# V of each batch formed with the weights held and turned afterwards, a ring of four for the weight chunks, and one written-out list for each engine behind the last scores, in a transformer layer on one core

## The chip, the core and the metric

The kernel runs on one core of a Trainium2 chip. A core has five engines that run side by side, each with a list of its own that it works through strictly in order: TensorE (PE; its weight loads are shown apart as PEld), VectorE (DVE), ScalarE (ACT), GpSimd (POOL) and SyncE (SP), which here only issues DMAs. They wait for one another with semaphores. The metric is the device time of one execution in microseconds (us).

## What is computed

```python
x = L0_attn_x                                   # (4, 256, 512), fp32
x = layernorm(x + attn(x, w_qkv, w_o))          # 32 heads of 16, 8 KV groups, rotary, causal softmax
x = layernorm(x + ffn(x, ...))
# ffn:
base = x @ W_base.T + b_base
gate = softmax(x @ W_gate.T)                    # 8 experts
thr  = sigmoid(x @ W_thr + b_thr) / 8
w    = relu(gate - thr);  w = w / sum(w)        # a sum of 0 counts as 1
moe  = einsum('ner,ne,eor->no', h, w, B_w) * 2  # h = x @ A_w, rank 16
return base + moe
```

## The kernel before, in words

**Units and steps.** Batch b (0 to 3) and KV group g (0 to 7) make a unit u = 8b + g, 32 in all. The program is a loop over steps j. In step j, PE forms the scores of unit j in three pieces (`scores`, L486 and L489, into the PSUM banks `score0` and `score1`), of which DVE takes the row maxima (`maximum`, L877); the transposed scores of unit j-4 (`scores_t`, L509 and L511, into `st0` and `st1`), of which ACT takes the exponentials (`exps`, L660) and POOL cuts off the part above the diagonal (`mask`, L1209); and probabilities times values of unit j-5 (`values`, L531, into `o_ps`). Each second step DVE reads a pair of units out of `o_ps` and divides (`read_values` L894, `normalize` L899 to L906), ACT and POOL split the result into a high and a low part (`attn_high` L669, `attn_low` L1215).

**Dense work.** All dense products are made of three matmuls of split fp32 (`three`, L392 to L394: high by high, low by high, high by low). Each product is cut into quarters, and the table `PLAN` says which quarters stand early and which late (behind the bar) in a step: q = qkv (`q20.1` is quarter 1 of part 0 of batch 2; part 2 holds K and V), w = attention output, y = turning the normalised rows, a = adapter and gate products, f = base FFN, h = turning the weighted adapter rows, m = adapter output. Each engine's list is built from the same table, so when PE's quarter moves to another step, the work that empties its bank moves too.

**QKV.** A part of qkv leaves PSUM in pieces: ACT copies the halves swapped (`swapped`, L649 and L650), DVE multiplies by cosines (`roped_cos`, L862), POOL by sines and adds (L1184, L1188, L1194), ACT and POOL split into three bf16 parts (`split_first` L727, `split_second` L731, L1201), and DMAs lay them out in `q_aug` and `k_aug`. V of a batch is the last two quarters of part 2: tokens on the partitions, x as the held operand, 24 matmuls with 128 columns, and one ACT copy into `v_one` (`value_copy`, L634).

**Weights.** The matrices wo, wb, ag, bw arrive in ten chunks through a ring of three slots (`raw`); SP issues a chunk in the step before the one in which ACT and DVE split it (`high` L616, L836).

**LayerNorm.** For a row tile, DVE adds the residual (L933) and takes the statistics (L939, L940), POOL makes the reciprocal deviation (`inverse_deviation`, L1220 to L1222), ACT normalises (L700), and PE turns the result (L547), which ACT and DVE split (L680, L917). For the FFN's residual POOL adds the bias row (`add_bias`, L1227). The statistics lie in buffers of two tiles, so the third LayerNorm waits for the first.

**The end.** The scores end in step 31. Steps 32 to 36 go on with `scores_t`, `values` and dense quarters, and the rest is one long entry, 37.

Of the kernel before, what the change touches and what calls it, by code (L numbers as in the profile page):

```python
# [14 lines left out]
P = 128  # L15
# [9 lines left out]
EPS = 1e-5  # L25
# [37 lines left out]
SPLIT_STEP = {(1, 0): 0, (1, 1): 1, (1, 2): 2, (2, 0): 6, (2, 1): 8, (2, 2): 8, (3, 0): 14, (3, 1): 15, (3, 2): 19}  # L63
# [3 lines left out]
KINDS = {"q": "qkv", "w": "wo", "y": "yT", "a": "adapt", "f": "ffn", "h": "hT", "m": "moe"}  # L67
X_TOK_STEP = (11, 17, 25, 33)


def build(nc, xT, x, wqkv, wo, wb, ag, bw, bbase, bthr, tab, out):
    ctx = ExitStack()
    with ctx:
# [73 lines left out]
        raw_in = [sem(f"raw_in{i}") for i in range(3)]  # L147
# [9 lines left out]
        v_step = sem("v_step")  # L157
# [27 lines left out]
        ACC, TURN = ("qkv", "wo", "adapt", "ffn"), ("max", "yT", "hT")  # L185

        def pieces(j, late):

            found = []
            for word in PLAN.get(j, "|").split("|")[late].split():  # L190
                name, _, q = word.partition(".")
                found.append(((KINDS[name[0]], int(name[1]), int(name[2])), int(q) if q else None))
            return found
# [8 lines left out]
        def dense_of(j):  # L202

            return [task for late in (False, True) for task, q in pieces(j, late) if q == 3]
# [15 lines left out]
        steady = [t for t in begun if t not in (("qkv", 0, 2), ("qkv", 1, 2)) and t[:2] not in (("ffn", 2), ("wo", 3), ("adapt", 3), ("ffn", 3))]  # L220
# [3 lines left out]
        tail = [("wo", 3, 0), ("wo", 3, 1), ("ffn", 2, 0), ("ffn", 2, 1), ("adapt", 3, 0), ("ffn", 3, 0), ("ffn", 3, 1)]  # L224
        for i, t in enumerate(tail):
            banks[t] = (*score, *accs)[i % 4]
# [24 lines left out]
        def held(n):  # L251

            if n < first_chunks:
                place = (raw[:, 0:2 * S], raw[:, 2 * S:4 * S], raw[:, 4 * S:8 * S], x_tok[:, :, :].rearrange("p t d -> p (t d)"))[n]
                return place.rearrange("p (k n) -> p k n", n=S)
            return raw[:, slot(n) * QKV:slot(n) * QKV + chunks[n][1]]

        def slot(n):
            return (n - first_chunks) % 3
# [4 lines left out]
        def arrived(n):  # L264
            return 16 if n < first_chunks else 16 * ((n - first_chunks) // 3 + 1)
# [6 lines left out]


# [11 lines left out]
        def _(sp):  # L285
            def load_chunk(n):
                if n >= first_chunks:
                    sp.wait_ge(raw_lo, max(n - 2, first_chunks))
# [55 lines left out]
            def store(b, t):  # L344
                sp.wait_ge(ln_done, nth(("ffn", b, t), LN) + 1)
                sp.dma_start(out[b][:, t, :], s_of(b)[:, t, :]).then_inc(stored[t], 16)

            for j in range(STEPS):
                for n in chunk_step:
                    if chunk_step[n] == j + 1:  # L350
                        load_chunk(n)
                for b in range(B):
# [20 lines left out]
            for kind, b, t in dense_of(STEPS - 1) + dense_of(STEPS):  # L373
                if kind == "ffn" and (b, t) != (B - 1, 1):
                    store(b, t)
            sp.wait_ge(last_done, 1)
            sp.dma_start(out[B - 1][:, 1, 0:S], s_of(B - 1)[:, 1, 0:S]).then_inc(stored[1], 16)
# [5 lines left out]
        def _(pe):  # L383
# [12 lines left out]
            def bank_free(task):  # L396

                owner = last_user(task)
                if owner is None:
                    if task in tail:  # L400
                        pe.wait_ge(score_free, 3 * UNITS)
# [5 lines left out]
            def dense_quarter(task, q):  # L407
# [6 lines left out]
                if kind == "qkv":  # L414
# [31 lines left out]
                else:  # L446
# [871 lines left out]
```

## Time and profile before

| | |
|---|---|
| time, median of 3 runs | 223.17 us (223.17 to 223.58) |
| the profiled execution's own time | 223.77 us |
| its span, first to last instruction in the profile | 221.7 us |
| granted clock of TensorE, mean | 0.997 of full speed |
| busy: PE, PEld, DVE, ACT, POOL | 207.5, 156.8, 173.5, 121.0, 119.3 us |
| chain that ended last, by engine | PE 74%, DVE 15%, ACT 4%, issue 3%, DMA 2%, POOL 1% |

The profiled execution is one run; 223.77 - 221.7 = 2.07 us of its time lie outside the span. Shares of busy time are means over stages that have different limits. In a row of the timeline the first number is the start in us from the start of the span, the second the time that the row covers, then engine, line, operation, and output<-inputs; a number in brackets is the time for which the engine had been idle just before, with what ended the wait. Matmuls overlap, so the time from the start of one to the start of the next, and not the second number, says what a matmul costs PE.

### The profile page before, as it was taken

What the parts mean: (1) busy time and instruction counts of PE and PEld (TensorE: products, weight loads), DVE (VectorE), ACT (ScalarE), POOL (GpSimd) and SP (SyncE); (2) the same over time, 40 slices, a digit from 0 to 9 for tenths busy, and PEclk for the clock granted to TensorE, in tenths of its full rate; (3) what the DMA queues carried; (4) which work ended last, traced back from release to release, by engine and by line L of the source; (5) the groups of instructions that cost most, each with busy time, mean ns of one, the idle gap of its engine ahead of it and who ended that gap; (6) DMA issues with size and microseconds to landing.
All of it is one profiled execution on the core that took longest, in us unless ns stands there. A gap on an engine that the chain in (4) does not pass through costs nothing.

```text
span 221.7 us, 5043 instructions
## 1 busy us (share of the span) xinstructions
PE 207.5 (94%) x1930; PEld 156.8 (71%) x1930; DVE 173.5 (78%) x356; ACT 121.0 (55%) x237; POOL 119.3 (54%) x181
## 2 busy tenths in 40 slices
PE   6999999999999989999999999999999999978990
PEld 6899989877677656677776666777666566756860
DVE  6798578989698998897878979697979655674664
ACT  4675616984968474666555543465634667313321
POOL 5000148895899686676863254774424379323412
PEclk9999999999999999999999999999999999999998
DMA  5937920884120944011005902011000031100112
GB/s 199 364 102 192 275 80 4 231 218 151 33 70 4 281 111 110 2 35 65 6 0 132 223 8 73 26 49 50 3 3 2 2 98 49 47 0 3 47 47 95
DMA packets 14823, 19.35 MB, mean 87 GB/s; under 512 B 2512, under 2 KB 8144, under 8 KB 14800
## 3 DMA queue, kind: packets, MB, share of 16 engines
q1 hardware_dynamic: 14224, 18.71, 28.7%
q10 hardware_dynamic: 576, 0.33, 0.5%
q8 instruction: 15, 0.25, 0.5%
q14 instruction: 8, 0.07, 0.1%
HBM read 8.93 MB, written 2.10 MB: 50 GB/s over the span
## 4 chain that ended last, share of the span: by engine, by line
PE 74%; DVE 15%; ACT 4%; issue 3%; DMA 2%; POOL 1%; POOLq 0%; DVEq 0%; ACTq 0%
PE acc L392 12%; PE acc L394 10%; PE acc L393 10%; PE o_ps L531 10%; PE score L486 8%; PE score L489 5%; PE st L511 5%; DVE neg_max L877 3%; PE st L509 3%; DVE stats L939 2%; DMA xT_raw<-in_xT 2%; DVE o_turn L901 1%; PE turn L547 1%; DVE o_turn L894 1%; PE turn L539 1%
## 5 line engine op out<-in xcount | busy, mean ns | idle before, releaser
L877 DVE TENSOR_REDUCE neg_max<-score 128x2 f32<-128x512 f32 (+1 forms) x96 | 62.2, 675 | 17.7 <-PE score L489 17.4
L660 ACT ACTIVATE prob<-st 128x512 f32<-128x512 f32 x96 | 53.7, 594 | 35.4 <-PE st L511 32.9
L1209 POOL TENSOR_SCALAR_AFFINE_SELECT prob<-prob 128x512 f32<-128x512 f32 x64 | 40.8, 648 | 34.4 <-ACT prob L660 33.7
L486 PE MATMUL score<-k_aug,q_aug 96*128 96x128 bf16 (+1 forms) x256 | 44.2, 248 | 1.5 <-DVE neg_max L877 1.3
L489 PE MATMUL score<-mask_b,ident_b 128*128 128x128 bf16 x256 | 41.9, 219 | 0.0
L486 PEld LDWEIGHTS score<-k_aug,q_aug 96*128 96x128 bf16 x256 | 25.1, 98 | 10.5 <-DVE neg_max L877 3.5
L531 PE MATMUL o_ps<-prob,v_one 128*32 128x128 f32 (+1 forms) x512 | 27.4, 332 | 0.4 <-POOL prob L1209 0.4
L489 PEld LDWEIGHTS score<-mask_b,ident_b 128*128 128x128 bf16 x256 | 25.2, 98 | 3.4
L531 PEld LDWEIGHTS o_ps<-prob,v_one 128*32 128x32 f32 x512 | 13.4, 109 | 15.0 <-issue 8.6
L511 PE MATMUL st<-q_aug,k_aug 98*128 98x512 bf16 x64 | 19.4, 384 | 0.0
L1184 POOL TENSOR_TENSOR swapped<-swapped,tables 128x512 f32<-128x512 f32 (+1 forms) x8 | 8.6, 1076 | 15.7 <-ACT swapped L650 15.6
L1215 POOL TENSOR_TENSOR aT_lo<-attn,aT_hi 128x256 fp32r<-128x256 f32 x16 | 11.7, 734 | 8.2 <-ACT aT_hi L669 8.0
L1220 POOL TENSOR_SCALAR var_eps<-mean_var 128x1 f32<-128x1 f32 x15 | 3.6, 240 | 20.5 <-DVE mean_var L940 19.9
L894 DVE STREAM_TRANSPOSE o_turn<-o_ps 128x512 f32<-128x512 f32 x16 | 11.1, 695 | 2.4 <-PE o_ps L531 2.4
L509 PE MATMUL st<-q_aug,k_aug 98*128 98x512 bf16 x32 | 12.2, 382 | 0.7 <-ACT prob L660 0.6
L1188 POOL TENSOR_TENSOR qk<-roped_cos,swapped 128x512 f32<-128x512 f32 (+1 forms) x8 | 9.9, 1236 | 4.4 <-DVE roped_cos L862 3.9
L392 PE MATMUL acc<-xT_hi,wq_hi 128*128 128x256 f32 x36 | 11.1, 307 | 0.4 <-DVE wq_lo L836 0.3
L392 PE MATMUL acc<-wo_hi,aT_hi 128*128 128x512 f32 x24 | 11.3, 472 | 0.0
L1201 POOL TENSOR_TENSOR part<-qk,part 128x512 bf16<-128x512 f32 (+1 forms) x9 | 10.4, 1160 | 1.3 <-ACT part L731 1.3
L1194 POOL TENSOR_TENSOR qk<-qk,part 128x512 f32<-128x512 f32 (+1 forms) x9 | 9.6, 1075 | 2.3 <-ACT part L727 2.3
L901 DVE TENSOR_TENSOR o_turn<-o_turn,o_inv 128x256 f32<-128x256 f32 x16 | 10.1, 632 | 0.5
L394 PE MATMUL acc<-xT_hi,wq_lo 128*128 128x256 f32 x36 | 10.0, 279 | 0.0
(241 smaller groups left out, 542.4 us busy)
## 6 DMA issues: line engine op xcount, KB each, us to landing
q_aug<-part SPq DMA_DIRECT2D x21, 256.0 KB, 3.5
x_tok<-in_x SPq DMA_DIRECT2D x4, 512.0 KB, 4.2
xT_raw<-in_xT SPq DMA_DIRECT2D x3, 512.0 KB, 4.8
k_aug<-part SPq DMA_DIRECT2D x21, 64.0 KB, 3.0
raw<-in_wo SPq DMA_DIRECT2D x4, 256.0 KB, 5.1
raw<-in_wb SPq DMA_DIRECT2D x4, 256.0 KB, 3.9
out<-raw SPq DMA_DIRECT2D x4, 256.0 KB, 2.1
q_aug<-part SPq DMA_DIRECT2D x6, 128.0 KB, 2.3
```

What stands on the lines that cost most here:

```text
L392: pe.matmul(dst, a_hi, b_hi, start=first, stop=False)
L393: pe.matmul(dst, a_hi, b_lo, start=False, stop=False)
L394: return pe.matmul(dst, a_lo, b_hi, start=False, stop=last)
L486: pe.matmul(score[use % 2][:, i * width:(i + 1) * width], q[0:ROWS, R * g + r, t * P:(t + 1) * P], k[0:ROWS, g, 0:width], start=True, stop ...
L489: last = pe.matmul(score[use % 2][:, (i + 1) * width - P:(i + 1) * width], ident_b[:, :], mask_b[:, :], start=False, stop=True)
L509: last = pe.matmul(st[use % 2][:, :], k[:, g, P:S], q[:, R * g:R * g + R, P:S], start=True, stop=True)
L511: last = pe.matmul(st[use % 2][:, :], k[:, g, 0:P], q[:, R * g + 2 * n:R * g + 2 * n + 2, :], start=True, stop=True)
L531: last = pe.matmul(o_ps[QUAD * r:QUAD * (r + 1), odd * S + kb * P:(odd + 1) * S], v_one[:, b % V_RING, kb, g, :], (late if kb else early)[ ...
L660: act.activation(prob[:, i, n * 512:(n + 1) * 512], st[use % 2][:, :], ACT.Exp, scale=SCALE).then_inc(exp_done, 1)
L877: dve.tensor_reduce(neg_max[:, n % 2, at:at + heads, t], score[use % 2][:, :].rearrange("p (h k) -> p h k", h=heads), AX.X, ALU.max, negat ...
L894: dve.transpose(o_turn[:, :, :, :].rearrange("p o k c -> p (o k c)"), o_ps[:, :]).then_inc(o_read, 1)
L1209: pool.affine_select(out=v, in_=v, compare_op=ALU.is_ge, fill=0.0, base=0, pattern=[[0, R], [1, P]], channel_multiplier=-1).then_inc(maske ...
```

## The change

**V.** The two V quarters of a batch now hold the weights and stream x: 12 matmuls with 256 columns give V with its features on the partitions. ACT copies this to `vT` (half of `swapped`; for batch 0 a part of `prob`), PE turns it with two transposes (the new tasks `v00`, `v10`, `v20`, `v30` of the plan, in steps 1, 3, 9 and 21), and ACT copies it into `v_one`.

**The plan of steps 0 to 9.** Three quarters of part 2 of batch 1 are done ahead of step 0 instead of two, and the following qkv quarters are shifted. ACT and POOL do `split_second` of the step before ahead of emptying a qkv bank instead of behind it.

**Weights.** Four slots of smaller size, issued two steps ahead.

**Statistics.** Four buffers instead of two; in steps 16 and 26 DVE takes the statistics behind the third maximum of the step instead of ahead of the second.

**The end.** Steps stop at 32. Behind them each engine has a list that is written out. PE's: the rest of `scores_t` (S) of units 29 to 31 stands between quarters of wo of batch 3, then `values` (V), and the dense rest. The last banks are chosen by hand (`after_maxima`, `after_exps`, `after_values`). Batch 3 keeps its LayerNorm rows in `v_one`, `swapped` and `roped_cos`. The adapter outputs of batch 2 (`m20`, `m21`) are apart from their FFN quarters too.

On DVE, in steps 1 to 3, the list before was this (`score` rows are maxima, a pair of units ends with the two `m_part` rows; the cosine row `roped_cos<-st0` empties part 2 of batch 1):

```order
L877 TENSOR_REDUCE neg_max<-score1 128x2 [waits score_full]
L877 TENSOR_REDUCE neg_max<-score0 128x4 [waits score_full]
L877 TENSOR_REDUCE neg_max<-score1 128x2 [waits score_full]
L888 CAST m_part0<-turn 16x128 [waits turn_full]
L889 TENSOR_TENSOR m_part1<-turn,m_part0 16x128 [waits dve_chain]
L877 TENSOR_REDUCE neg_max<-score0 128x2 [waits score_full]
L862 TENSOR_TENSOR roped_cos<-st0,tables 128x256 [waits swap_done,v_step,rope_done,acc_full]
```

In the changed kernel DVE has there:

```order
L943 TENSOR_REDUCE neg_max<-score1 128x2 [waits score_full]
L928 TENSOR_TENSOR roped_cos<-st0,tables 128x256 [waits swap_done,vT_done,rope_done,acc_full]
L943 TENSOR_REDUCE neg_max<-score0 128x4 [waits score_full]
L943 TENSOR_REDUCE neg_max<-score1 128x2 [waits score_full]
L954 CAST m_part0<-turn 16x128 [waits turn_full]
L955 TENSOR_TENSOR m_part1<-turn,m_part0 16x128 [waits dve_chain]
L943 TENSOR_REDUCE neg_max<-score0 128x2 [waits score_full]
```

The cosine row has moved up past three maxima and the pair's `m_part` rows; the maximum behind it is the first of unit 2.

On PE, behind the last FFN quarter of step 32, the list before went on with `scores_t` of unit 29, `values` of unit 28 and the FFN of batch 1 (`wb` rows):

```order
L511 MATMUL st1<-q_aug1,k_aug1 128x512 [waits exp_done]
L511 MATMUL st0<-q_aug1,k_aug1 128x512 [waits exp_done]
L531 MATMUL o_ps<-prob,v_one 32x256 [waits o_read,masked]
L531 MATMUL o_ps<-prob,v_one 32x256 x3
L531 MATMUL o_ps<-prob,v_one 32x128 x4
L509 MATMUL st1<-q_aug1,k_aug1 128x512 [waits exp_done]
L547 MATMUL turn<-ident,raw 128x128 [waits ln_done,turn_free]
```

Now wo of batch 3 (`wo` rows) stands there in place of the values:

```order
L538 MATMUL st1<-q_aug1,k_aug1 128x512 [waits exp_done]
L538 MATMUL st0<-q_aug1,k_aug1 128x512 [waits exp_done]
L415 MATMUL score0<-wo_hi,aT_hi 128x512 [waits attn_lo,score_free]
L416 MATMUL score0<-wo_lo,aT_hi 128x512
L417 MATMUL score0<-wo_hi,aT_lo 128x512
L536 MATMUL st1<-q_aug1,k_aug1 128x512 [waits exp_done]
L415 MATMUL score0<-wo_hi,aT_hi 128x512 [waits attn_lo]
```

The values of units 28 and 29 follow behind all of unit 31's `scores_t` but the last, those of units 30 and 31 behind that one.

On POOL the list behind step 32 is now this (`raw<-raw,b_row` is `add_bias`; the `AFFINE_SELECT` rows are the masks of units 29, 30 and 31):

```order
L1310 TENSOR_TENSOR raw<-raw,b_row 128x512 [waits ln_done]
L1296 TENSOR_TENSOR aT_lo<-attn,aT_hi 128x256 [waits attn_hi]
L1290 AFFINE_SELECT prob<-prob 128x4x128 [waits exp_done]
L1290 AFFINE_SELECT prob<-prob 128x512 [waits exp_done]
L1303 TENSOR_SCALAR var_eps<-mean_var 128x1 [waits stat_done]
L1304 TENSOR_TENSOR rstd<-var_eps,half 128x1 [waits pool_chain]
L1305 TENSOR_SCALAR shift<-mean_var,rstd 128x1 [waits pool_chain]
...
L1310 TENSOR_TENSOR raw<-raw,b_row 128x512 [waits ln_done]
```

Behind it come another reciprocal deviation and the mask of unit 31. Before, a mask stood at the head of its step, and POOL reached it step by step.

The diff's core, with lines left out:

```diff
 V_RING = 3
+RAW_RING = 4
+RAW_SLOT = 3 * QKV // RAW_RING
+LN_RING = 4
-STEPS = UNITS + LAG_PV
+STEPS = UNITS + 1
...
-    0: "q12.2 |", 1: "q12.3 | q20.0", 2: "q20.1 | q20.2", 3: "q20.3 | q21.0 q21.1", 4: "q21.2 | q21.3", 5: "q22.0 | q22.1",
+    0: "q12.3 |", 1: "v00 q20.0 | q20.1", 2: "q20.2 |", 3: "v10 q20.3 | q21.0", 4: "q21.1 | q21.2", 5: "q21.3 | q22.0",
...
+    33: "S29.0 S29.1 w30.0 S29.2 w30.1 S30.0 S30.1 w31.0 S30.2 w31.1 S31.0 S31.1 y20 V28 V29 S31.2 y21 a20.0 V30 V31 "
+        "a20.1 w30.2 a20.2 a20.3 f20.0 w30.3 f20.1 f20.2 w31.2 w31.3 f11.0 f11.1 y30 f11.2 f11.3 a30.0 a30.1 y31 "
+        "f30.0 f30.1 f30.2 h20 h21 a30.2 a30.3 f30.3 f21.0 f21.1 f21.2 f21.3 m21 f20.3 h30 h31 m20 f31.0 f31.1 m30 "
+        "f31.2 f31.3 m31 |",
...
+LATE_STATS = (16, 26)
...
-                    sp.wait_ge(raw_lo, max(n - 2, first_chunks))
+                    sp.wait_ge(raw_lo, max(n - RAW_RING + 1, first_chunks))
...
-                    if chunk_step[n] == j + 1:
+                    if chunk_step[n] == j + 2:
...
-                        for k in range(KC):
-                            c = slice((q - 2) * P, (q - 1) * P)
-                            last = three(value_bank(b)[:, S + (q - 2) * P:S + (q - 1) * P], x_hi[:, k, c], x_lo[:, k, c],
-                                         wq_hi[:, k, QK:QKV], wq_lo[:, k, QK:QKV], k == 0, k == KC - 1)
+                        for k in (2 * (q - 2), 2 * (q - 2) + 1):
+                            last = three(value_bank(b)[:, S:2 * S], wq_hi[:, k, QK:QKV], wq_lo[:, k, QK:QKV],
+                                         x_hi[:, k, :], x_lo[:, k, :], k == 0, k == KC - 1)
...
-                act.activation(v_one[:, b % V_RING, :, :, 0:DH].rearrange("p t g d -> p (t g) d"),
-                               acc[:, S:2 * S].rearrange("p (n d) -> p n d", d=DH), ACT.Copy).then_inc(v_step, 1)
+                act.activation(vT_of(b), value_bank(b)[:, S:2 * S], ACT.Copy).then_inc(vT_done, 1)
+
+            def value_turned(b):
+
+                act.wait_ge(turn_full, nth(("value", b, 0), TURN) + 1)
...
```

## Rows read from the trace of the kernel before

**Rows 1.** The page: busy time of each engine.

```profile
PE 207.5 (94%) x1930; PEld 156.8 (71%) x1930; DVE 173.5 (78%) x356; ACT 121.0 (55%) x237; POOL 119.3 (54%) x181
```

**Rows 2.** Timeline of PE, K and V of batch 0, then the first scores.

```profile
13.39 0.28 PE L392 MATMUL o_ps<-xT_hi,wq_hi 128*128 128x256 f32 x1
14.80 0.22 PE L392 MATMUL st<-wq_hi,xT_hi 128*128 128x128 f32 x1
17.43 0.34 PE L392 MATMUL acc<-aT_hi,wq_hi 128*128 128x256 f32 x1
...
27.48 0.22 PE L486 MATMUL score<-k_aug,q_aug 96*128 96x128 bf16 x1
```

**Rows 3.** Timeline of PE, a turn of four transposes and what follows it.

```profile
176.96 0.60 PE L547 MATMUL turn<-ident,raw 128*128 128x128 f32 x4
177.31 0.48 PE L392 MATMUL acc<-wb_hi,wq_hi 128*128 128x512 f32 x1
```

**Rows 4.** Timeline of ACT in the first steps.

```profile
27.20 0.63 ACT L727 ACTIVATE part<-qk 128x512 bf16<-128x512 f32 x1 [0.64 <-DMA k_aug<-part]
...
32.60 0.63 ACT L731 ACTIVATE part<-qk 128x512 bf16<-128x512 f32 x1 [4.77 <-POOL qk L1194]
```

**Rows 5.** Timeline of DVE in the first steps.

```profile
34.42 1.29 DVE L877 TENSOR_REDUCE neg_max<-score 128x4 f32<-128x512 f32 x2 [0.55 <-PE score L489]
36.73 0.40 DVE L862 TENSOR_TENSOR roped_cos<-st,tables 128x256 f32<-128x256 f32 x1
```

**Rows 6.** Busy time, steps 3 to 10; columns: PE, PEld, DVE, ACT, POOL, clock, DMA.

```profile
36.20:70.60 34.40, 33.85 (x361) 26.56 (x360) 30.97 (x55) 25.78 (x50) 29.08 (x34) 1.00 0.40 114
```

**Rows 7.** Timeline of ACT, splitting a weight chunk.

```profile
53.02 0.63 ACT L616 ACTIVATE wb_hi<-raw 128x512 fp32r<-128x512 f32 x1 [3.08 <-DMA raw<-in_wb]
```

**Rows 8.** Timeline of PE, the two `scores_t` that waited behind it.

```profile
54.71 0.39 PE L509 MATMUL st<-q_aug,k_aug 98*128 98x512 bf16 x1 [0.17 <-ACT prob L660]
58.84 0.39 PE L509 MATMUL st<-q_aug,k_aug 98*128 98x512 bf16 x1 [0.38 <-ACT prob L660]
```

**Rows 9.** Timeline of PE, step 16: second and third scores.

```profile
98.89 0.22 PE L489 MATMUL score<-mask_b,ident_b 128*128 128x128 bf16 x1
99.19 0.28 PE L486 MATMUL score<-k_aug,q_aug 96*128 96x256 bf16 x1
```

**Rows 10.** Busy time from step 33 on; columns as in rows 6.

```profile
175.40:215.95 40.55, 37.41 (x241) 27.65 (x240) 25.24 (x66) 16.98 (x38) 18.18 (x34) 1.00 0.11 39
```

**Rows 11.** Timeline of PE from step 33 on.

```profile
185.14 0.86 PE L531 MATMUL o_ps<-prob,v_one 128*32 128x256 f32 x16 [0.39 <-POOL prob L1209]
...
196.75 0.39 PE L393 MATMUL acc<-wb_lo,yT_hi 128*128 128x512 f32 x1
196.98 0.40 PE L394 MATMUL acc<-wb_hi,yT_lo 128*128 128x512 f32 x1
198.93 0.63 PE L547 MATMUL turn<-ident,qk 128*128 128x128 f32 x4 [1.55 <-ACT qk L700]
...
204.50 0.33 PE L392 MATMUL score<-ag_hi,wq_hi 128*128 128x138 f32 x1 [0.71 <-DVE wq_hi L917]
...
213.60 0.50 PE L392 MATMUL score<-bw_hi,wq_hi 128*128 128x512 f32 x1 [0.37 <-DVE wq_hi L1064]
...
215.56 0.39 PE L394 MATMUL acc<-bw_hi,wq_hi 128*128 128x512 f32 x1
```

**Rows 12.** Timelines of ACT and POOL at the start of step 33.

```profile
175.89 1.09 ACT L660 ACTIVATE prob<-st 128x512 f32<-128x512 f32 x2 [1.20 <-PE st L511]
...
177.56 0.22 POOL L1220 TENSOR_SCALAR var_eps<-mean_var 128x1 f32<-128x1 f32 x1 [2.86 <-DVE mean_var L940]
...
178.72 1.23 POOL L1209 TENSOR_SCALAR_AFFINE_SELECT prob<-prob 128x512 f32<-128x512 f32 x2
180.50 0.73 POOL L1215 TENSOR_TENSOR aT_lo<-attn,aT_hi 128x256 fp32r<-128x256 f32 x1 [0.55 <-ACT aT_hi L669]
181.19 1.27 POOL L1227 TENSOR_TENSOR raw<-raw,b_row 128x512 f32<-128x512 f32 x1
```

More of the change, by code:

```diff
@@ L202, in dense_of @@
         def dense_of(j):
-            return [task for late in (False, True) for task, q in pieces(j, late) if q == 3]
+            found = [piece for late in (False, True) for piece in pieces(j, late)]
+            return [("ffn", *task[1:]) if task[0] == "moe" else task for task, q in found
+                    if task[0] == "moe" or q == 3 and not (task[0] == "ffn" and task[1] >= 2)]
         def evacuated(j):
@@ L219, in build @@
         begun += [task for j in range(STEPS + 1) for late in (False, True) for task, q in pieces(j, late) if q == 0]
-        steady = [t for t in begun if t not in (("qkv", 0, 2), ("qkv", 1, 2)) and t[:2] not in (("ffn", 2), ("wo", 3), ("adapt", 3), ("ffn", 3))]
+        tail = [task for task, q in pieces(STEPS, False) if q == 0]
+        steady = [t for t in begun if t not in (("qkv", 0, 2), ("qkv", 1, 2), *tail)]
         banks = {t: accs[i % 2] for i, t in enumerate(steady)}
@@ L372, in _ @@
                         store(b, t)
[L373 to L375 removed]
+            sp.wait_ge(acc_free, nth(("wo", B - 2, 1), EVAC) + 1)
+            sp.dma_start(x_tok[:, :, :], x[B - 1]).then_inc(x_in, 16)
+            store(1, 0)
+            store(1, 1)
+            store(2, 1)
+            store(2, 0)
+            store(3, 0)
             sp.wait_ge(last_done, 1)
[L377 removed]
+            sp.dma_start(out[B - 1][:, 1, 0:S], s_of(B - 1, 1)[:, 0:S]).then_inc(stored[1], 16)
             sp.wait_ge(stored[0], 16 * B)
@@ L554, in turn @@
                 if kind == "yT":
-                    turn_rows(task, y_of(b)[:, t, :], ln_done, nth(("wo", b, t), LN) + 1)
+                    turn_rows(task, y_of(b, t), ln_done, nth(("wo", b, t), LN) + 1)
                 if kind == "moe":
-                    adapters(t)
-                if kind == "hT" and (b, t) != (B - 1, 1):
+                    adapters(b, t)
+                if kind == "value":
+                    take(task, TURN, turn_full, turn_free)
+                    pe.wait_ge(vT_done, b + 1)
+                    for i in range(NT):
+                        last = pe.transpose(turn_ps[:, i * P:(i + 1) * P], vT_of(b)[:, i * P:(i + 1) * P], ident[:, :])
+                    last.then_inc(turn_full, 1)
+                if kind == "hT" and not (b >= 2 and t == 1):
                     take(task, TURN, turn_full, turn_free)
@@ L581, in _ @@
                     dense_quarter(task, q)
-            for q in range(2):
+            for q in range(3):
                 dense_quarter(("qkv", 1, 2), q)
@@ L606, in _ @@
                 dense(j, True)
-            dense(STEPS, False)
+            for word in PLAN[STEPS].rstrip(" |").split():
+                name, _, q = word.partition(".")
+                if name[0] == "S":
+                    scores_t(int(name[1:]), int(q))
+                elif name[0] == "V":
+                    values(int(name[1:]))
+                else:
+                    task = KINDS[name[0]], int(name[1]), int(name[2])
+                    if q:
+                        dense_quarter(task, int(q))
+                    else:
+                        turn(task)
         @block.scalar
@@ L707, in turn @@
                     h_turned(task)
+                if task[0] == "value":
+                    value_turned(task[1])
             def gate(b):
@@ L780, in _ @@
                     turn(task)
+                for b in range(1, B):
+                    for i in range(3):
+                        if SPLIT_STEP[b, i] == j - 1:
+                            split_second(b, i)
                 for kind, b, t in evacuated(j):
@@ L790, in _ @@
                         high(n)
-                for b in range(1, B):
-                    for i in range(3):
-                        if SPLIT_STEP[b, i] == j - 1:
-                            split_second(b, i)
                 for b in range(1, B):
@@ L1094, in _ @@
                 for task in dense_of(j - 1):
-                    if task[0] in LN:
+                    if task[0] in LN and j not in LATE_STATS:
                         statistics(task)
@@ L1103, in _ @@
                     maximum(j, 2)
+                for task in dense_of(j - 1):
+                    if task[0] in LN and j in LATE_STATS:
+                        statistics(task)
                 for task in turns(j, False):
@@ L1236, in _ @@
                         add_bias(b, t)
+                for b in range(1, B):
+                    for i in range(3):
+                        if SPLIT_STEP[b, i] == j - 1:
+                            split_second(b, i)
                 for kind, b, t in evacuated(j):
```

281 lines of the change are left out of this document (165 added, 116 removed), and 9 rows, old and new, of the table PLAN.

## The prediction

> **What bounds the kernel now.** I read the page's busy times first: PE is busy 207.5 us, far ahead of DVE's 173.5 [rows 1]. So the question for each edit is whether it takes time off PE's list, or a wait that PE has. Then I read PE's timeline from start to start, since matmuls overlap; ACT's and DVE's timelines where PE stands behind them; and busy time by stretch, to see where DVE is too full to follow a faster PE. In steps 3 to 10 it nearly is: 30.97 of 34.40 us, against PE's 33.85 [rows 6]. At the end it is not: from step 33 on DVE is busy 25.24 of 40.55 us [rows 10], and PE stands still for single results [rows 11].
>
> **V on PE.** Twenty-four matmuls with 128 columns start from 14.80 to 17.43, 2.63 us or 0.11 each. Twelve with 256 columns, the K part of the same task, start from 13.39 to 14.80, 1.41 us or 0.12 each [rows 2]. V in its new form is twelve of the second kind: 2.63 - 1.41 = 1.22 us less for each batch. Its two transposes are half of the turn that takes 177.31 - 176.96 = 0.35 us [rows 3], so 0.18; with the switch to and fro I take 0.2. Net 1.0 per batch, at most 4.1 for four batches, if all of it is on the path. ACT gets one more copy per batch, below 0.63 [rows 4]; ACT is busy 121.0 us in all [rows 1], and the plan puts the turn a step or more ahead of the first values that need it.
>
> By the rows a matmul of 128 columns costs PE the same as one of 256 [rows 2]. The Trainium skill says otherwise: "TensorE: Matmul & The Clock Gate", Part 2, step 3 (fill), has the throughput as purely N cycles, one column each. By that rule 24 x 128 and 12 x 256 columns would cost the same, V would save nothing, and the turns would be pure cost. The two stretches of the trace, with the same columns and 2.63 against 1.41 us, disagree with it at this size; the row decides, and the rule's outcome is a rival below.
>
> **Batches 0 and 1: nothing.** The first scores start at 27.48 [rows 2], behind the rows of `k_aug`, for which ACT waits until 27.20 [rows 4]. V of batch 0 lies ahead of that wait and vanishes in it, as does the third quarter of q12 that now goes ahead of step 0. Then DVE sets the pace. The cosine product that empties part 2 of batch 1 took 0.40 at 36.73 and stood behind all maxima of unit 2; it now stands ahead of the first, which started at 34.42 [rows 5]. Its input is copied by ACT behind `split_second`, which stood until 32.60 waiting 4.77 us for POOL [rows 4]; three copies behind that, of at most 0.63 each, put the product at about 34.3 and the maximum at 34.7. That is 0.3 late, made good when the product is missing later. So 0 by step 3; bounds: +0.3 lost, 1.2 gained if PE's shorter V counts at once.
>
> **Steps 3 to 10.** PE's list is lighter by V of batch 2, 1.22, less two turns at 0.2, so 0.8. The ring takes away another cost. ACT stood 3.08 us at 53.02 for a chunk from DMA [rows 7], with the exponentials queued behind, and PE then waited 0.17 and 0.38 for exponentials [rows 8]. With the load a step earlier and one slot more, the 3.08 are covered, since a step is 4.3 us here (34.40 us for eight [rows 6]). Together 0.8 + 0.55 = 1.35; starts show a little more than the waits (below), and I take 1.4. Lower bound 0, if DVE can't follow; upper bound DVE's idle time, 34.40 - 30.97 = 3.4 [rows 6].
>
> **Steps 16, 17 and 21, 26.** V of batch 3 saves 1.22. The late statistics let the second maximum of step 16 start sooner: between two matmuls of the scores PE lost most of 99.19 - 98.89 = 0.30 [rows 9]; I take 0.2, and the same for the like place in step 26. DVE must follow here as well, but works below its limit after step 10, so 1.25 for V and this stall with a little taken off, and the 0.2 of step 26 pays for the turn v30. Bounds 0 and 1.7.
>
> **The end.** Step 33 starts at 175.40 [rows 10] and the last matmul at 215.56 [rows 11]: 40.16 us. In it PE waited 0.39, 1.55, 0.71 and 0.37 [rows 11], together 3.02. From start to start the longest is 198.93 - 196.98 less the pitch of 196.98 - 196.75 = 0.23, so 1.72 where the row says 1.55; with that 0.17 for each, 3.7. The matmuls stay the same, so 36.5 us of work. What stalls in the new list? Two places by adding rows. First S29.2, behind five matmuls at 0.23 (1.15): it needs the bank that the exponentials of S29.0 free. These started 175.89 - 175.40 = 0.49 after the matmul, take 1.09 / 2 = 0.55 [rows 12], and now have `attn_high` in front, for which I set 0.5: 1.55 to 1.6, a stall of 0.45. Second V31. PE has in front of it 21 matmuls of 512 columns at 0.23 (4.8), two turns (0.7), three groups of values at most 0.86 (2.6) [rows 11] and six small matmuls at 0.11 (0.7), with the 0.45 in all 9.2. POOL has in front of it, with mask 31 itself, two `add_bias` of 1.27, an `attn_low` of 0.73, three masks of 1.23, and two deviations of 178.72 - 177.56 = 1.16 each [rows 12], in all 9.3. Where it starts decides: it had 2.86 idle there [rows 12], so the start may be 1 us ahead of S29.0 or 0.3 behind; PE waits 0 to 0.4, I take 0.2. So 36.5 + 0.45 + 0.2 = 37.15, a gain of 3.0. Bounds: 0, if each wait that goes comes back elsewhere, and 3.7. The chain behind the last matmul is not touched. The stores of batches 1 and 2 are issued later in SP's list, ahead of batch 3's, and nothing but the end waits for them.
>
> **Sum.** 0 + 1.4 + 1.25 + 3.0 = 5.65. Against the profiled execution, 223.77 - 5.65 = 218.1; that run was 0.6 above the median of 223.17, and the median goes to 217.5.
>
> **The rivals.**
> - B: DVE follows everywhere and no new wait comes. Gain 4 x 1.0 (V) + 0.55 (ring) + 0.4 (statistics) + 3.7 (end) = 8.7, so 214.5. For it: DVE has 3.4 idle in steps 3 to 10 [rows 6]. Against it: DVE's hold on steps 1 and 2, and the wait for the fill at 27.20.
> - C: DVE is the pacer through steps 0 to 10, and gives nothing there; and half of the waits at the end come back (1.5). Gain 1.25 + 1.5 = 2.75, so 220.4. For it: DVE at 30.97 of 34.40 is an average [rows 6], and in front of it stands a product that has moved ahead of a maximum.
> - D, slower: POOL's single list at the end. V30, V31 and the wo quarters behind them all stand behind its 9.3 us of work, which it did step by step before. It decides when POOL needs more than 9.3 + 5.65 = 15 us for it, 1.6 times the rows; at twice, V31 is 9.3 late and the time about 226.8. Against it: the durations above are from the same place, with DVE and ACT at work beside it. The longest wait for POOL in the rows is 4.77 [rows 4], and one like it would leave 222.0.
> - E: V saves nothing. The end (3.0), the ring (0.55) and the statistics (0.4), less four turns at 0.2, of which one is hidden: 3.3, so 219.9. Against it: 2.63 and 1.41 [rows 2]. The rule of the Trainium skill named above is what would bring it.
>
> **How the numbers follow.** Forecast (A) 0.58, B 0.12, C 0.20, D 0.06, E 0.04. A's own range is 215.9 to 219.0: V31 and S29.2 free or twice as long, and 0.5 to 2.5 in steps 3 to 10. The range that should hold 8 in 10 leaves out most of B (0.09), the upper part of C (0.05) and D (0.06): 215.5 to 220.8. Faster by over 0.2%, about what a measurement of this kernel can tell from no change: A, B, E and C but for its worst, 0.88. C where the end gives back all that steps 16 and 17 gained, 0.05 within 0.2%. Slower 0.07: D, and 0.01 for C with a loss in steps 1 and 2.
>
> **What would show it.** V: twelve rows of 128x256 with a pitch of 0.12 and a turn for each batch. First scores still at about 27.2 to 27.5, and step 3 as before. ACT's wait for `wb` gone, and the `scores_t` behind it on time; step 10 about 1.4 earlier than before, step 18 about 2.65. From S29.0 to the last matmul about 37.15 us, with waits at S29.2 and V31 and at no other place. Wrong if PE's starts in steps 3 to 10 stand behind DVE's maxima, if the pitch of V is 0.23, or if from S29.0 on another wait of half a microsecond comes up: first where `w30.2` and `w30.3` wait for POOL's two `attn_low`, and where y30 and y31 wait for LayerNorm.

## The result, and the profile after

The changed kernel took 221.27 us (median, 220.37 to 222.63), the kernel before 223.88 us in the runs beside it (223.08 to 225.38). The ratio is 0.988, 95% interval 0.985 to 0.991. It is faster, by 2.6 us instead of the 5.7 forecast, and lies 0.5 us above the upper end of the range. Of the 2.6, some 0.3 lie outside the span (last section).

The profiled execution took 221.26 us, its span is 219.5. The page's busy times of the changed kernel:

```profile
PE 204.4 (93%) x1890; PEld 154.3 (70%) x1890; DVE 174.1 (79%) x355; ACT 122.5 (56%) x240; POOL 118.5 (54%) x181
```

PE lost 3.1 us of work [rows 1], and the span 2.2 us. To see where, I cut the program at starts on PE that both kernels have: the first scores of units 0, 4, 10, 16 and 18, the start of S29.0, and the last matmul. The windows of the kernel before, cut so (columns as in [rows 6]; the last number is the GB/s that DMAs moved):

```profile
27.48:40.32 12.84, 12.52 (x131) 11.69 (x128) 10.25 (x18) 6.00 (x13) 8.30 (x9) 1.00 0.21 70
40.32:66.78 26.46, 25.91 (x277) 19.78 (x275) 23.87 (x43) 19.98 (x39) 22.69 (x26) 1.00 0.48 134
66.78:93.60 26.82, 25.87 (x263) 17.35 (x261) 24.40 (x45) 16.36 (x30) 19.41 (x23) 1.00 0.40 105
93.60:103.27 9.67, 9.59 (x107) 7.50 (x106) 6.94 (x15) 5.87 (x11) 7.13 (x13) 1.00 0.18 58
103.27:175.40 72.13, 71.35 (x673) 48.38 (x672) 59.31 (x140) 37.95 (x83) 38.02 (x61) 1.00 0.16 44
175.40:215.56 40.16, 37.02 (x240) 27.65 (x240) 24.85 (x66) 16.98 (x38) 18.18 (x34) 1.00 0.10 35
```

The same windows of the changed kernel:

```profile
27.80:41.48 13.68, 10.95 (x107) 9.25 (x108) 10.40 (x18) 6.83 (x15) 9.47 (x10) 1.00 0.28 95
41.48:67.50 26.02, 25.41 (x272) 19.41 (x271) 23.88 (x42) 20.33 (x39) 20.61 (x24) 1.00 0.49 136
67.50:94.64 27.14, 26.00 (x262) 17.36 (x261) 24.70 (x45) 16.78 (x31) 19.74 (x24) 1.00 0.35 94
94.64:103.57 8.93, 8.50 (x94) 6.24 (x93) 7.46 (x15) 5.45 (x10) 6.77 (x13) 1.00 0.18 62
103.57:176.13 72.56, 71.73 (x675) 48.73 (x673) 59.09 (x139) 38.43 (x84) 38.88 (x63) 1.00 0.17 44
176.13:213.60 37.47, 36.08 (x241) 28.20 (x240) 25.37 (x66) 16.85 (x37) 17.83 (x34) 1.00 0.11 36
```

The end gives 40.16 - 37.47 = 2.7 us. All of steps 0 to 32 together give nothing: +0.84, -0.44, +0.32, -0.74, +0.43, in sum 0.4 us longer. In the first window PE has 12.52 - 10.95 = 1.57 us less work, and the window is 0.84 longer: there PE is not what sets the pace in the changed kernel.

The pitch of V is as forecast. V of batch 0 in the changed kernel, its first matmul and the first of the task that follows:

```profile
15.22 0.28 PE L415 MATMUL st<-xT_hi,wq_hi 128*128 128x256 f32 x1
...
16.63 0.28 PE L415 MATMUL acc<-aT_hi,wq_hi 128*128 128x256 f32 x1
```

Twelve matmuls in 1.41 us, where 24 took 2.63 [rows 2].

In the first steps ACT and DVE of the changed kernel show this, in place of [rows 4, 5]:

```profile
32.93 0.63 ACT L784 ACTIVATE part<-qk 128x512 bf16<-128x512 f32 x1 [0.75 <-POOL qk L1275]
33.59 0.38 ACT L699 ACTIVATE swapped<-st 64x256 f32<-64x256 f32 x1
34.00 0.38 ACT L700 ACTIVATE swapped<-st 64x256 f32<-64x256 f32 x1
34.40 0.39 ACT L673 ACTIVATE swapped<-st 128x256 f32<-128x256 f32 x1
```

```profile
34.91 0.42 DVE L928 TENSOR_TENSOR roped_cos<-st,tables 128x256 f32<-128x256 f32 x1 [1.38 <-ACT swapped L673]
35.26 1.28 DVE L943 TENSOR_REDUCE neg_max<-score 128x4 f32<-128x512 f32 x2
```

`split_second` on ACT waits for POOL, the three copies of q12 stand behind it, DVE stands 1.38 us for the third, and the maximum behind the product starts at 35.26 where it was 34.42; counted from the first scores (27.80 and 27.48) that is 7.46 instead of 6.94 us. PE waits for this maximum, which it did not before. The row maxima of the pair that follows go through a DMA to `scores_t` of unit 0, and PE waits for that DMA too:

```profile
35.99 0.28 PE L513 MATMUL score<-k_aug,q_aug 96*128 96x256 bf16 x1 [0.81 <-DVE neg_max L943]
...
41.04 0.60 PE L538 MATMUL st<-q_aug,k_aug 98*128 98x512 bf16 x2 [0.82 <-DMA q_aug<-m_part]
```

ACT's wait of 3.08 us for the chunk [rows 7] is gone (the row has no bracket), and PE's two waits for exponentials, 0.17 and 0.38 [rows 8], are gone too. In their place PE waits once for a maximum, as long as for both together:

```profile
52.29 0.63 ACT L660 ACTIVATE wb_hi<-raw 128x512 fp32r<-128x512 f32 x1
```

```profile
56.94 0.28 PE L513 MATMUL score<-k_aug,q_aug 96*128 96x256 bf16 x1 [0.57 <-DVE neg_max L943]
```

At the end the waits of [rows 11] are gone, and two are new, at S29.2 and V31:

```profile
178.54 0.39 PE L536 MATMUL st<-q_aug,k_aug 98*128 98x512 bf16 x1 [1.11 <-ACT prob L710]
...
186.77 0.86 PE L558 MATMUL o_ps<-prob,v_one 128*32 128x256 f32 x16 [0.21 <-POOL prob L1290]
```

### The profile page after: what moved, and what is told of

Its sections match the earlier page's. It is cut to its first block, busy times and chain, and to the rows that moved or that the text cites. A ratio compares the mean times of both kernels' runs of the same rounds, so it can differ in the third digit from the quotient of the medians.

```text
span 219.5 us, 4981 instructions
## 1 busy us (share of the span) xinstructions
PE 204.4 (93%) x1890; PEld 154.3 (70%) x1890; DVE 174.1 (79%) x355; ACT 122.5 (56%) x240; POOL 118.5 (54%) x181
## 3 DMA queue, kind: packets, MB, share of 16 engines
HBM read 8.93 MB, written 2.10 MB: 50 GB/s over the span
## 4 chain that ended last, share of the span: by engine, by line
PE 54%; DVE 19%; POOL 10%; issue 5%; ACT 4%; DMA 3%; SPq 2%; POOLq 0%; DVEq 0%; ACTq 0%
PE o_ps L558 7%; PE acc L415 7%; PE score L513 6%; PE acc L417 6%; PE acc L416 5%; DVE neg_max L943 5%; PE st L538 4%; PE score L516 4%; DVE o_turn L969 3%; POOL prob L1290 3%; PE score L608 3%; PE st L536 2%; DMA k_aug<-part 2%; DVE roped_cos L928 2%; SPq L337 2%
## 5 line engine op out<-in xcount | busy, mean ns | idle before, releaser
L415 PE MATMUL acc<-xT_hi,wq_hi 128*128 128x256 f32 x40 | 12.3, 308 | 0.0
L969 DVE TENSOR_TENSOR o_turn<-o_turn,o_inv 128x256 f32<-128x256 f32 x16 | 11.7, 731 | 0.6
L719 ACT ACTIVATE aT_hi<-attn 128x256 fp32r<-128x256 f32 x16 | 6.6, 412 | 8.4 <-DVE attn L974 8.3
L416 PE MATMUL acc<-xT_lo,wq_hi 128*128 128x256 f32 x40 | 11.2, 279 | 0.0
L417 PE MATMUL acc<-xT_hi,wq_lo 128*128 128x256 f32 x40 | 11.1, 278 | 0.0
```

Of the source, the lines that this page charges most:

```text
L415: pe.matmul(dst, a_hi, b_hi, start=first, stop=False)
L416: pe.matmul(dst, a_hi, b_lo, start=False, stop=False)
L417: return pe.matmul(dst, a_lo, b_hi, start=False, stop=last)
L969: link(dve.tensor_tensor(o_norm.rearrange("p k (o d) -> p k o d", o=2), o_turn[:, :, :, 0:DH].rearrange("p o k d -> p k o d"), o_inv[:, :, ...
```

## The experiments

The start of an execution differs from run to run (last section), so besides the medians I compare stretches of the profiled executions, one for each kernel, cut as above: "0 to 4" is from the first scores of unit 0 to those of unit 4, and so on. Before has its stretch from the first K matmul to the first scores in 27.48 - 13.39 = 14.09. Each ratio is to before as measured beside that kernel, and before's median moved by half a microsecond from group to group; so medians of different kernels that differ by less are not told apart. The diffs are against the changed kernel where nothing else is said, and show the lines that matter, long ones cut with "...". All kernels:

| kernel | median us | ratio to before | K to scores | 0 to 4 | 4 to 10 | 10 to 16 | 16 to 18 | 18 to S29.0 | to last matmul |
|---|---|---|---|---|---|---|---|---|---|
| before | 223.39 to 223.88 | 1 | 14.09 | 12.84 | 26.46 | 26.82 | 9.67 | 72.13 | 40.16 |
| changed | 221.27 | 0.988 (0.985 to 0.991) | 14.00 | 13.68 | 26.02 | 27.14 | 8.93 | 72.56 | 37.47 |
| tail_only | 220.62 | 0.986 (0.982 to 0.990) | 14.08 | 12.80 | 26.91 | 26.83 | 9.68 | 72.15 | 37.45 |
| old_v | 222.51 | 0.994 (0.991 to 0.996) | 15.37 | 12.55 | 26.92 | 27.33 | 9.41 | 72.15 | 37.44 |
| q12_later | 220.81 | 0.987 (0.983 to 0.990) | 13.99 | 12.78 | 26.99 | 27.17 | 8.95 | 72.57 | 37.46 |
| dve_relief | 220.10 | 0.984 (0.980 to 0.988) | 14.04 | 13.58 | 25.69 | 26.79 | 8.95 | 72.56 | 37.46 |
| ring_only | 220.03 | 0.986 (0.983 to 0.988) | 14.09 | 12.81 | 26.13 | 26.83 | 9.68 | 72.17 | 37.43 |
| plan_back | 221.26 | 0.990 (0.988 to 0.993) | 14.01 | 13.48 | 26.80 | 26.85 | 8.94 | 72.58 | 37.43 |
| exps_first | 220.98 | 0.989 (0.987 to 0.991) | 14.01 | 13.45 | 26.02 | 27.14 | 8.93 | 72.56 | 37.15 |
| best | 220.85 | 0.988 (0.986 to 0.990) | 13.93 | 13.47 | 26.78 | 26.83 | 8.95 | 72.55 | 37.18 |
| v23_only | 220.95 | 0.987 (0.983 to 0.990) | 14.13 | 13.48 | 26.12 | 27.08 | 8.95 | 72.70 | 37.44 |
| x3_later | 221.51 | 0.989 (0.985 to 0.992) | 14.07 | 12.78 | 27.01 | 27.15 | 8.94 | 72.55 | 37.46 |
| v23_x3 | 222.21 | 0.993 (0.991 to 0.996) | 14.11 | 13.48 | 26.91 | 27.11 | 8.94 | 72.73 | 37.18 |
| split_back | 219.93 | 0.984 (0.980 to 0.987) | 14.06 | 12.80 | 25.99 | 27.16 | 8.93 | 72.50 | 37.43 |
| ring_split_fwd | 221.02 | 0.989 (0.986 to 0.992) | 14.16 | 13.46 | 25.98 | 27.23 | 9.68 | 72.13 | 37.43 |
| v23_split | 219.82 | 0.982 (0.979 to 0.985) | 14.09 | 12.76 | 25.37 | 26.82 | 8.87 | 72.74 | 37.44 |
| plan_split | 218.83 | 0.978 (0.975 to 0.981) | 14.09 | 12.79 | 25.30 | 26.82 | 8.87 | 72.55 | 37.44 |

**The end alone.** Everything up to step 32 as before.

```diff
-    0: "q12.3 |", 1: "v00 q20.0 | q20.1", 2: "q20.2 |", ...
+    0: "q12.2 |", 1: "q12.3 | q20.0", 2: "q20.1 | q20.2", ...
...
-RAW_RING = 4
+RAW_RING = 3
-LATE_STATS = (16, 26)
+LATE_STATS = ()
```

> The kernel before with only the new end (the lists behind step 32, the last banks and the four statistics buffers that they need): V, plan of steps 0 to 32, ring and statistics as before. If the end is worth what the trace shows from S29.0 on (40.16 against 37.46 us): 2.7 us below before, about the same as the changed kernel or up to 0.7 faster. Rival (the end is only shorter because everything ahead of it was late): 2.0 or less below before, slower than the changed kernel.

By the intervals it is not told from the changed kernel, and its last stretch is 37.45. The end is worth 2.7 us by itself; the rest of the change nets nothing.

**V as before, the rest as changed.**

```diff
-                        for k in (2 * (q - 2), 2 * (q - 2) + 1):
-                            last = three(value_bank(b)[:, S:2 * S], wq_hi[:, k, QK:QKV], wq_lo[:, k, QK:QKV],
+                        for k in range(KC):
+                            c = slice((q - 2) * P, (q - 1) * P)
+                            last = three(value_bank(b)[:, S + (q - 2) * P:S + (q - 1) * P], x_hi[:, k, c], x_lo[:, k, c],
...
```

> The changed kernel with V formed as before (24 matmuls of 128 columns, no turn), everything else as changed. Theory 1 (DVE paces steps 1 to 16): PE's longer list fits into its waits there, and only the 1.2 of V of batch 3 in steps 16 and 17, less the turn, shows: 0.5 to 1.2 us slower than the changed kernel. Rival (V turned round gives its 4 us, and something else loses them): about 4 us slower than the changed kernel.

1.2 us slower than the changed kernel, at the edge of what theory 1 gave, but at other places: 1.37 ahead of the first scores (the third quarter of q12 with the old V makes PE late for them), 0.9 in steps 4 to 10, 0.2 in 10 to 16, 0.5 in 16 to 18, and 1.1 and 0.4 back in steps 0 to 4 and behind step 18. So V turned round does save PE time in steps 4 to 10, and something in steps 0 to 4 takes it back.

**The last quarter of q12 later, and less work for DVE.** First the one, then the other:

```diff
-    0: "q12.3 |", 1: "v00 q20.0 | q20.1", ...
+    0: "|", 1: "q12.3 v00 q20.0 | q20.1", ...
```

> The changed kernel with the last quarter of q12 put back into step 1, so that its bank is emptied in step 2. Theory 1 (DVE is late from the first steps, because the cosine product stood 1.38 us for ACT ahead of the first maximum of unit 2): the maximum moves from 35.26 back to about 34.4, PE's wait for q_aug<-m_part of 0.98 at step 4 goes, and the time falls by 0.6 to 1.0 us against the changed kernel, to about 3.3 to 3.7 us below before. Theory 2 (the chunk loads, issued a step sooner, delay the DMA that scores_t of unit 0 waits for): that wait stays and the time does not move.

```diff
-                dve.scalar_tensor_tensor(lo, held(n), scale, hi.bitcast(F32), ALU.mult,
...
+                    dve.scalar_tensor_tensor(lo[..., 0:w], held(n)[..., 0:w], scale, hi[..., 0:w].bitcast(F32), ALU.mult,
...
```

> The changed kernel with DVE's low splits of the ten weight chunks cut to 32 columns, and the products with wo, wb, ag and bw using the high part in place of the low part, so PE has the same matmuls and DVE some 6 to 7 us less work in steps 1 to 11. Theory 1 (DVE paces these steps): PE's waits for maxima in steps 3 to 12 go, and the time falls by 2 to 3.5 us against the changed kernel. Rival (PE or the chain through ACT and POOL paces): under 0.5 us.

The second kernel leaves out the low parts of the weight chunks but for 32 columns, so it does not compute the layer; it is there for its times. With q12 later, steps 0 to 4 give back 0.9 and PE's wait for the DMA goes, so theory 2 fell; but steps 4 to 10 take 0.97, and theory 1's gain does not show either. Relieved of its splits, DVE lets steps 4 to 16 be 0.7 shorter, a third of the least that theory 1 asked for. DVE's work counts there, but it isn't what takes the whole of the 2.65 us that were forecast up to step 18.

**The ring on top of the end.** The diff is against tail_only.

```diff
-RAW_RING = 3
+RAW_RING = 4
...
-                    if chunk_step[n] == j + 1:
+                    if chunk_step[n] == j + 2:
```

> The kernel with only the new end, and in addition the ring of four slots with the load issued two steps ahead; V, plan and statistics as before. If the ring is worth what PE's two waits for exponentials show (0.55 to 1.3 us): both waits (steps 6 and 7) gone, steps 4 to 10 some 0.6 to 1.2 us shorter than with the new end alone, and the time as much less, about 219.5 to 220. Rival (the time goes to DVE instead): steps 4 to 10 unchanged.

Steps 4 to 10: 26.91 to 26.13, 0.78 shorter. Only one of PE's two waits for exponentials went, 0.61 in tail_only; the other, 0.39, stayed, so it is not the chunk that causes it. Before itself had 26.46, and 0.17 at the first wait, since that depends on when the chunk lands; against before the ring gives 0.33.

**The old plan of steps 0 to 9 with the new V; the exponentials first; both.**

```diff
-    0: "q12.3 |", 1: "v00 q20.0 | q20.1", 2: "q20.2 |", 3: "v10 q20.3 | q21.0", ...
+    0: "q12.2 |", 1: "q12.3 v00 | q20.0", 2: "q20.1 | q20.2", 3: "v10 q20.3 | q21.0 q21.1", ...
```

> The changed kernel with the plan of steps 0 to 9 as before (two quarters of q12 ahead of step 0, later ones a step or half a step later), with V turned round and its turns kept. Theory 3 (steps 0 to 4 are paced by DVE, ACT and POOL, not PE, so the quarters that the new plan takes out of them cost PE time in steps 4 to 10): steps 0 to 4 back to about 12.8 us from 13.7, steps 4 to 10 about 25.2 instead of 26.0, time 1.2 to 2.0 us below the changed kernel, about 219.2 to 220. Rival (V turned round saves nothing that shows, whatever the plan): as the changed kernel or the one with the new end alone, 220.6 to 221.2.

```diff
-    33: "S29.0 S29.1 w30.0 S29.2 w30.1 S30.0 S30.1 ...
+    33: "S29.0 S29.1 w30.0 S29.2 S30.0 w30.1 S30.1 ...
...
+            exps(29, 0)
+            exps(29, 1)
             attn_high(13)
-            for u in (29, 30):
-                for n in range(3):
-                    exps(u, n)
+            exps(29, 2)
+            for n in range(3):
+                exps(30, n)
```

> The changed kernel with ACT doing the first two exponentials of unit 29 ahead of the high split of pair 13, and PE doing S30.0 ahead of w30.1. In the changed kernel S29.2 waited 1.11 us, since that split stood ahead of the exponentials and waited 2.16 us for DVE. If that wait is a plain loss: the stretch from S29.0 to the last matmul falls from 37.46 to about 36.6, the time by 0.7 to 1.0 us. Rival (the wait only moves to w30.1, which needs the same split through POOL): less than 0.3.

> Both of the last two edits in one kernel. If they add: 2 to 3 us below the changed kernel, about 218.5. If V saves nothing and the wait only moves: no better than the kernel with the new end alone, 220.6.

Theory 3 failed as it stood: steps 0 to 4 stay at 13.48, and steps 4 to 10 get longer. The exponentials give 0.3 us; the wait moves to w30.1, as the rival had it (PE, exps_first):

```profile
178.21 0.50 PE L415 MATMUL score<-wo_hi,aT_hi 128*128 128x512 f32 x1 [0.64 <-POOL aT_lo L1298]
```

The two together gave no more than either.

**V turned round for batches 2 and 3 only; x of batch 3 split later; both, with the exponentials first.**

```diff
+                    elif b < 2:
+                        for k in range(KC):
+                            c = slice((q - 2) * P, (q - 1) * P)
...
```

```diff
-X_HIGH_STEP, X_LOW_STEP = 2, 3
+X_HIGH_STEP, X_LOW_STEP = 5, 5
```

> The changed kernel with V turned round for batches 2 and 3 only; batches 0 and 1 have V as before and the plan of steps 0 to 9 is that of before; ring, late statistics and the new end stay. Theory 4 (the turns of batches 0 and 1 cost time in steps 0 to 4, where PE stands behind ACT's copies of V and DVE's maxima; V of batch 2 saves some of its 0.8 us in steps 4 to 10): steps 0 to 4 at 12.8 us instead of 13.7, steps 4 to 10 at 25.4 to 26.1, 10 to 18 as changed or better; 0.9 to 1.5 us below the changed kernel, some 219.5 to 220. Rival (V of batch 2 is eaten by DVE's maxima, whatever happens in steps 0 to 4): steps 4 to 10 no shorter than with the ring alone, 26.1, and the time as with ring and new end alone.

> The kernel with the last quarter of q12 back in step 1, and in addition the split of x of batch 3 (1.05 us of ACT, 1.2 to 1.7 us of DVE) moved from steps 2 and 3 to step 5. If work on ACT and DVE in steps 2 to 4 sets the pace there: PE's wait of 0.98 us for an exponential in step 4 goes and steps 0 to 10 get 0.7 to 1.5 us shorter than the 39.77 of that kernel without the move. Rival (the chain of PE, DVE and the PSUM banks alone sets it): under 0.3 us.

> V turned for batches 2 and 3 only, the exponentials of unit 29 first, and the split of x of batch 3 in step 5. If the three edits add: 1.5 to 2.5 us below the changed kernel, near 219. If DVE's maxima set steps 4 to 10 whatever comes first: no better than V of batches 2 and 3 alone.

Theory 4 fell: with V of batches 0 and 1 and the plan of before, steps 0 to 4 still take 13.48. Nor does the work of ACT and DVE on x set them: moved to step 5 it gives nothing, and costs 0.8 in steps 4 to 10 of the third kernel. What v23_only still shares with the changed kernel in these steps, and ring_only does not, is small: the order of `split_second`. ACT of v23_only in step 2:

```profile
35.34 0.63 ACT L797 ACTIVATE part<-qk 128x512 bf16<-128x512 f32 x1 [1.87 <-POOL qk L1288]
35.99 0.38 ACT L712 ACTIVATE swapped<-st 64x256 f32<-64x256 f32 x1
```

ACT waits 1.87 us for POOL, and the copies that empty q12's bank stand behind that wait.

**The order of `split_second`.** Undone for batch 1 in the changed kernel; added alone to ring_only; undone in v23_only; undone with the plan of before and the new V of all four. The last two undo it for batches 1 to 3. The edit in ACT, for batch 1 (POOL's is the same):

```diff
-                for b in range(1, B):
+                for b in (2, 3):
                     for i in range(3):
                         if SPLIT_STEP[b, i] == j - 1:
                             split_second(b, i)
                 for kind, b, t in evacuated(j):
...
+                for b in (1,):
+                    for i in range(3):
+                        if SPLIT_STEP[b, i] == j - 1:
+                            split_second(b, i)
```

> The changed kernel with one thing undone for batch 1 alone: ACT and POOL do split_second behind emptying a qkv bank again, as before, and not ahead of it. Theory 5 (this order puts ACT's wait for POOL in front of the copies of q12, for which DVE and then PE wait): the cosine product of q12 starts about 1.5 us sooner, steps 0 to 4 fall from 13.68 to 12.6 to 13.0 us, and the time by 0.6 to 1.0 us if steps 4 to 10 do not take it back. Rival (q12 a step sooner is what costs, the order does not): steps 0 to 4 unchanged within 0.2.

> The kernel with the new end and the ring of four, and in addition only the new order of split_second, ahead of emptying a qkv bank. Theory 5: steps 0 to 4 rise from 12.81 to about 13.5, steps 4 to 10 from 26.13 by up to 1, and the time by 0.6 to 1.7 us. Rival: no change.

> V turned round for batches 2 and 3 only, plan of steps 0 to 9 and order of split_second as before, ring, late statistics and new end as changed. Theory 5: steps 0 to 4 at 12.8, and, without the wait of ACT for the fill, steps 4 to 10 at 25.3 to 25.7, so that V of batch 2 shows 0.4 to 0.8 of its saving; 10 to 18 as in the changed kernel; 1 to 1.8 us below the changed kernel, 219.3 to 220. Rival (DVE's maxima eat V of batch 2 in any case): steps 4 to 10 at 26.1 as with the ring alone.

> V turned round for all four batches, plan of steps 0 to 9 and order of split_second as before, the rest as changed. Theory 5: as with batches 2 and 3 only, with steps 0 to 4 at 12.8 to 13.1, since the turn of batch 1 in step 3 still waits for ACT's copy; 0.8 to 1.6 us below the changed kernel. Rival (the turn of batch 1 costs by itself): steps 0 to 4 stay at 13.5.

For steps 0 to 4 theory 5 held, both ways. Undone: from 13.68 to 12.80, the median 1.3 us below the changed kernel's, more than expected; the intervals of the two overlap. Added: 12.81 to 13.46, and 26.83 to 27.23 in steps 10 to 16, which was not foreseen, while steps 4 to 10 did not rise. ACT and DVE of split_back, where the copies no longer stand behind the wait:

```profile
31.90 0.38 ACT L699 ACTIVATE swapped<-st 64x256 f32<-64x256 f32 x1
...
32.98 0.62 ACT L784 ACTIVATE part<-qk 128x512 bf16<-128x512 f32 x1
```

```profile
33.22 0.42 DVE L932 TENSOR_TENSOR roped_cos<-st,tables 128x256 f32<-128x256 f32 x1
33.79 1.29 DVE L947 TENSOR_REDUCE neg_max<-score 128x4 f32<-128x512 f32 x2
```

The product starts without a wait, 5.72 us behind the first scores instead of 7.11. With the plan of before as well (plan_split) steps 4 to 10 fall to 25.30: against tail_only 1.61 us, the ring's 0.78 and 0.83 of V of batch 2. That kernel beats both before and the changed kernel, with 218.83 us and an interval clear of the changed kernel's; it gained more than expected. With V turned for batches 2 and 3 alone (v23_split) the stretches together are only 0.2 us longer.

## Why the prediction was wrong

The sum was 0 + 1.4 + 1.25 + 3.0. In the stretches it came as -0.84 (steps 0 to 4), 0.44 - 0.32 = 0.12 (4 to 16), 0.74 - 0.43 = 0.31 (from 16 to S29.0) and 2.7 (the end).

**V on PE: right.** 1.41 us and not 2.63, for the same columns; with the old plan and order around it (plan_split against ring_only, steps 4 to 10, in which one turn lies) batch 2 saved 0.83, and 0.8 was forecast. The Trainium skill, "TensorE: Matmul & The Clock Gate", Part 2, step 3, taken by itself, has both forms at the same cost. The trace before with 2.63 us and the trace after with 1.41 disagree with it at this size.

**Batches 0 and 1, "0 by step 3": the first step that failed.** I put the product "at about 34.3 and the maximum at 34.7", 0.3 late, "made good when the product is missing later". They came at 34.91 and 35.26; the first scores were 0.32 late by then, so the maximum was 0.52 late and the time for it not far out. What failed is that it was made good. PE stands 0.81 us for that maximum, and the pair's maxima, a DMA and `scores_t` of unit 0 stand behind it (0.82 us). I had the copies behind `split_second` and its wait for POOL, but put what waits behind them at nothing. Steps 0 to 4 lost 0.84 (0.61 in exps_first, whose lists are the same there; the DMA lands at other times), outside the bound of 0.3; split_back gives 0.88 back. In the kernels with the old plan (plan_back, v23_only, ring_split_fwd) the same order costs about 0.7 by another path: no wait for that DMA shows there.

**Steps 3 to 10, 1.4: the second.** Measured 0.44, with 0.32 lost again up to step 16. V was right in size (0.83). The ring's 0.55 was not: only the first of the two waits was the chunk's (ring_only), and in the changed kernel a wait of 0.57 for a maximum came where both had gone; dve_relief, with less work for DVE, has 0.24 there. And the plan's shift I left without a price. It takes quarters out of steps 0 to 4, where PE of the changed kernel stands idle, and puts one, 0.7 us of PE, into steps 4 to 10, where it doesn't: 25.99 (split_back) against 25.30 (plan_split). plan_split also undoes the order for batch 2, but PE waits 0.57 and 0.61 us in the two, so it is PE's work, 25.39 and 24.69, that differs. The 0.32 in steps 10 to 16 I did not separate: the order alone costs 0.40 there (ring_split_fwd), but plan_back has the same order and 26.85, and dve_relief 26.79.

**Steps 16, 17, 21 and 26, 1.25: over-sized.** 0.74 came up to step 18, and 0.43 went behind it. The late statistics gave 0.27 in steps 16 and 17 (old_v against tail_only), near the 0.2 taken, and nothing in step 26 (72.15 in both). V of batch 3 gave 0.5, because ACT's normalisation now stands waiting in front of an exponential for which PE waits; on ACT and PE, changed kernel:

```profile
101.99 0.81 ACT L751 ACTIVATE raw<-raw,shift,rstd 128x512 f32<-128x512 f32 x1 [1.75 <-POOL shift L1305]
102.71 0.57 ACT L710 ACTIVATE prob<-st 128x512 f32<-128x512 f32 x1
```

```profile
103.34 0.39 PE L538 MATMUL st<-q_aug,k_aug 98*128 98x512 bf16 x1 [0.43 <-ACT prob L710]
```

That the late statistics cause this wait is read from the trace and was not tried alone. The 0.43 behind step 18 comes with the new V (old_v has 72.15 there); about half is the turn v30, at the 0.2 taken for it, and the other half I did not separate.

**The end, 3.0: near, 2.7, in part by luck.** V31 waited 0.21, as taken. S29.2 waited 1.11 where 0.45 was forecast; that the sum is only 0.3 out is because 37.47 - 1.11 - 0.21 = 36.15 us were left without waits, where 36.5 was taken. `attn_high` in front of the exponentials was not 0.5 us long but stood 2.16 us for DVE. DVE's product of the pair ran beside POOL's `add_bias` and took 1.30, where the one of the pair before it took 0.42; that the one causes the other was not tried:

```profile
175.77 1.30 DVE L969 TENSOR_TENSOR o_turn<-o_turn,o_inv 128x256 f32<-128x256 f32 x1
```

```profile
175.51 1.28 POOL L1310 TENSOR_TENSOR raw<-raw,b_row 128x512 f32<-128x512 f32 x1
```

```profile
177.59 0.42 ACT L719 ACTIVATE aT_hi<-attn 128x256 fp32r<-128x256 f32 x1 [2.16 <-DVE attn L974]
```

**The rivals.** C (no gain through steps 0 to 10) came nearest, with 220.4, partly for the cause that it named (less work for DVE gives 0.33 in steps 4 to 10) and partly for one that it did not, an order on ACT. Its number is partly luck: it had 1.25 in steps 16 to 26 and 1.5 at the end, and 0.31 and 2.7 came. D did not come; POOL's list of the end held PE 0.21 us. (Its last number, 222.0, adds up to 222.3: 217.5 + 4.77.) E did not come either, since V's matmuls took 1.41 us.

## What to carry to other kernels

When an in-order engine gets a new order, price what now stands behind its known waits: the copies moved behind a wait of 1.87 us in v23_only came late by it, though no instruction was added, and so did what waits for them on DVE. And when a plan moves work of the busiest engine, ask for each stretch whether that engine sets the pace there: taking work out of a stretch where it waits gains nothing, and putting it into one where it doesn't costs its full length. An experiment that undoes one line of an order can be worth more than one that undoes a large part.

## What the runs showed of the chip

The start of an execution is not fixed. The first K matmul starts between 12.98 (plan_back) and 14.87 us (tail_only) in the profiled executions, for the same code up to there, because ACT waits longer or shorter for the first weights. The wait of ACT for the second piece of wq in tail_only, where before has 0.69:

```profile
8.00 0.63 ACT L661 ACTIVATE wq_hi<-raw 128x512 fp32r<-128x512 f32 x1 [2.19 <-DMA raw<-in_wqkv]
```

From there on, kernels with the same lists in a stretch repeat it within a few hundredths of a microsecond, apart from steps 4 to 10, where the landing of a chunk varies (26.46 and 26.91 in before and tail_only), and steps 0 to 4, where the landing of the pair's maxima does (13.68 and 13.45 in the changed kernel and exps_first). So differences of half a microsecond are read from stretches of one profile, not from spans.

What lies outside the span was 2.07 us before and 221.26 - 219.5 = 1.76 in the changed kernel. It goes with the kernel and not with the run: 2.0 to 2.1 in every run of before, v23_only, v23_x3 and v23_split, 1.7 to 1.8 in every run of the others. So 0.3 us of a difference between two medians can lie there and in no stretch; I have no cause for it.
